# Local attention: probabilities divided before they are transposed, sums from the exponentials, outputs made transposed

### What is the reference?

```python
def local_attention(q, k, v):
    ...
    bk, bv = (look_around(bk), look_around(bv))
    ...
    sim = jnp.einsum('bhwid,bhwjd->bhwij', bq, bk)
    ...
    sim = jnp.where(mask, -jnp.finfo(sim.dtype).max, sim)
    attn = jax.nn.softmax(sim, axis=-1)
    out = jnp.einsum('bhwij,bhwjd->bhwid', attn, bv)
    return out.reshape(b, h, n, d)

def _layer(x, wqkv, qs, ksc, wo, lg, lb, w1, b1, w2, b2):
    ...
    q = l2norm(q) * qs
    k = l2norm(k) * ksc
    q, k = rotary_xpos(q, k)
    o = local_attention(q, k, v)
    o = o.transpose(0, 2, 1, 3).reshape(b, n, INNER)
    x = x + o @ wo
    ...
```

### Which lines change?

The exponentials also give out their row sums. VectorE takes the reciprocals of these and divides the probabilities (128 x 1024 for a half) ahead of their transposition by TensorE. The values' product changes sides: the values are the loaded weights and the transposed probabilities stream through, so that the outputs come out transposed in the form the projection wants. The transposition of the outputs, their division, and the column of ones in the values are gone. One small maximum with a constant on VectorE becomes a tensor_tensor with a constant tile. The orders of TensorE, ScalarE and VectorE within a step are new; the second half's transposition of probabilities and its values move to the next step.

```diff
-        wv = sb("wv", [P, 2, 3, WH, WD + 1])
+        wv = sb("wv", [P, 2, 3, WH, WD])
         wnegmax = sb("wnegmax", [P, NT, 2, HP])
         wbias = sb("wbias", [P, NT, 2, HP])
         winv = sb("winv", [P, NT, 2, HP])
+        wsum = sb("wsum", [P, NT, 2, HP])
+        least = sb("least", [P, NT * WH])
         wprobs = sb("wprobs", [P, NT, 2, HP, 2 * WIN])
         wpT = sb("wpT", [P, NT, 2, HP, P])
-        on = sb("on", [P, NT, INNER])
         woT = sb("woT", [P, NT, HP, P])
 
...
+
+        def window_pipeline(eng, step):
+
+            for i in range(-1, NB + 2):
+                step(i, lambda s: 0 <= i - s < NB)
...
+            def add_halves(t, a, n, m):
+                pool.wait_ge(S(f"c_rot{t}{a}"), n + 1)
+                tt(rot[:, t, a], rot[:, t, a], rot2[:, t, a], ALU.add).then_inc(S(f"c_rs{t}{a}"), 1)
+
+            def key_norms(n, m):
                 pool.wait_ge(S("c_ss"), at("c_ss", 2 * n + 1))
+
+                if seen(n):
+                    pool.wait_ge(S("c_kn"), at("c_kn", 2 * n))
                 tt(k_rn[:], wss[:, 1], neg_half[:, 0:NT * WH], ALU.pow).then_inc(S("c_krn"), 1)
+
...
+            def step(i, on):
...
+                do(add_halves, 0, 1, 1)
+                do(add_halves, 0, 0, 1)
+                do(key_norms, 0)
+                do(norm_keys, 0)
+                do(add_halves, 0, 1, 0)
+                do(add_halves, 0, 0, 0)
+                do(query_norms, 0)
...
-        def head_out(t):
-
-            return unit_ps[t][:, :, 0:HP * (WD + 1)].rearrange("p r (h d) -> p r h d", h=HP)
-
...
-            def probs_T(t, n):
-                pe.wait_ge(S(f"c_exp{t}"), at(f"c_exp{t}", n + 1))
+            def probs_T(t, n, m):
+                pe.wait_ge(S(f"c_norm{t}"), n + 1)
                 for r in range(2):
                     for hp in range(HP):
                         last = tr(unit_ps[t][:, r, P * hp:P * hp + P], wprobs[:, t, r, hp], ident[:])
                 last.then_inc(S(f"c_pT_ps{t}"), 1)
 
-            def values(t, n, par):
+            def values(t, n, m):
+
                 pe.wait_ge(S(f"c_pT{t}"), at(f"c_pT{t}", n + 1))
                 if t == 0:
                     pe.wait_ge(S("c_v0"), n + 1)
                 else:
                     pe.wait_ge(S("c_v1"), at("c_v1", n + 1))
                     pe.wait_ge(S("c_vm"), 32 * (n + 1))
-                for r in range(2):
-                    for hp in range(HP):
-                        for j in range(2):
-                            tokens = ((0, 0), (2, 1))[t][j]
-                            last = mm(head_out(t)[WIN * j:WIN * j + WIN, r, hp], wpT[:, t, r, hp, WIN * j:WIN * j + WIN],
-                                      wv[:, par, tokens, 2 * hp + r], start=True, stop=True, skip_group_check=True,
-                                      tile_position=(0, WIN * j))
+                for hp in range(HP):
+                    for j in range(2):
+                        tokens = ((0, 0), (2, 1))[t][j]
+                        for r in range(2):
+                            c0 = P * hp + WIN * j
+                            last = mm(unit_ps[t][WD * r:WD * r + WD, 0, c0:c0 + WIN], wv[:, m, tokens, 2 * hp + r],
+                                      wpT[:, t, r, hp, WIN * j:WIN * j + WIN], start=True, stop=True, skip_group_check=True,
+                                      tile_position=(0, WD * r))
                 last.then_inc(S(f"c_pv{t}"), 1)
 
-            def out_T(t, n):
-                pe.wait_ge(S(f"c_on{t}"), at(f"c_on{t}", n + 1))
-                for hp in range(HP):
-                    last = tr(unit_ps[t][:, 0, P * hp:P * hp + P], on[:, t, P * hp:P * hp + P], ident[:])
-                last.then_inc(S(f"c_oT_ps{t}"), 1)
-
-            def project(t, n):
+            def project(t, n, m):
                 pe.wait_ge(S(f"c_oT{t}"), at(f"c_oT{t}", n + 1))
                 for hp in range(HP):
                     last = mm(unit_ps[t][:, 1, 0:D], woT[:, t, hp], wo[:, hp],
                               start=(hp == 0), stop=(hp == HP - 1), skip_group_check=True)
                 last.then_inc(S(f"c_y{t}"), 1)
 
...
-            def step(i, par, on):
-                ahead, front, core, last = on
-                n, nf, no, cp = base + i - 1, base + i, base + i - 2, 1 - par
-                if front:
-                    hidden_T(nf, par)
-                if last:
-                    project(0, no)
-                    out_T(1, no)
-                if core:
-                    score(0, n, cp)
-                if front:
-                    qk(nf, 1, 1, par)
-                    qk(nf, 0, 1, par)
-                if last:
-                    project(1, no)
-                if front:
-                    qk(nf, 1, 0, par)
-                if core:
-                    score(1, n, cp)
-                if front:
-                    qk(nf, 0, 0, par)
-                if core:
-                    probs_T(0, n)
-                if front:
-                    val(nf, 0, par)
-                if core:
-                    values(0, n, cp)
-                if front:
-                    val(nf, 1, par)
-                if core:
-                    out_T(0, n)
-                    probs_T(1, n)
-                if front:
-                    heads_T(nf, 1)
-                if core:
-                    values(1, n, cp)
-                if front:
-                    heads_T(nf, 0)
+            def step(i, on):
+                def do(what, s, *args):
+                    if on(s):
+                        what(*args, base + i - s, (base + i - s) % 2)
+
+                do(hidden_T, 0)
+                do(probs_T, 2, 1)
+                do(score, 1, 0)
+                do(qk, 0, 1, 1)
+                do(qk, 0, 0, 1)
+                do(values, 2, 1)
+                do(qk, 0, 1, 0)
+                do(val, 0, 1)
+                do(project, 2, 1)
+                do(qk, 0, 0, 0)
+                do(score, 1, 1)
+                do(val, 0, 0)
+                do(probs_T, 1, 0)
+                do(values, 1, 0)
+                do(heads_T, 0, 1)
+                do(heads_T, 0, 0)
+                do(project, 1, 0)
...
-            def softmax(t, n, par):
+            def softmax(t, n, m):
                 act.wait_ge(S(f"c_bias{t}"), at(f"c_bias{t}", n + 1))
                 for r in range(2):
                     for hp in range(HP):
                         h = 2 * hp + r
                         last = nc.scalar.activation(wprobs[:, t, r, hp], unit_ps[t][:, r, P * hp:P * hp + P], ACT.Exp,
-                                                    bias=wbias[:, t, r, hp:hp + 1], scale=q_rn[:, par, t, h:h + 1])
+                                                    bias=wbias[:, t, r, hp:hp + 1], scale=q_rn[:, m, t, h:h + 1],
+                                                    accum_out=wsum[:, t, r, hp:hp + 1])
                 last.then_inc(S(f"c_exp{t}"), 1)
 
-            def probs_out(t, n):
+            def probs_out(t, n, m):
                 act.wait_ge(S(f"c_pT_ps{t}"), at(f"c_pT_ps{t}", n + 1))
                 copy(wpT[:, t].rearrange("p r h q -> p (r h q)"),
                      unit_ps[t].rearrange("p r k -> p (r k)")).then_inc(S(f"c_pT{t}"), 1)
 
-            def out_T(t, n):
-                act.wait_ge(S(f"c_oT_ps{t}"), at(f"c_oT_ps{t}", n + 1))
+            def values_out(t, n, m):
+                act.wait_ge(S(f"c_pv{t}"), at(f"c_pv{t}", n + 1))
                 copy(woT[:, t].rearrange("p h q -> p (h q)"), unit_ps[t][:, 0]).then_inc(S(f"c_oT{t}"), 1)
 
...
-                copy(wv[:, par, t, :, 0:WD], front_bank[t][:].rearrange("p (h d) -> p h d", h=WH)).then_inc(S(f"c_v{t}"), 1)
...
+                copy(wv[:, m, t], front_bank[t][:].rearrange("p (h d) -> p h d", h=WH)).then_inc(S(f"c_v{t}"), 1)
...
+            def hidden_out(nf, m):
+                act.wait_ge(S("c_xT"), nf + 1)
+                copy(hT[:, m], front_bank[3][:, 0:T]).then_inc(S("c_hT"), 1)
+
+            def step(i, on):
+                def do(what, s, *args):
+                    if on(s):
+                        what(*args, base + i - s, (base + i - s) % 2)
+
+                do(hidden_out, 0)
+                do(probs_out, 2, 1)
+                do(square, 0, 1, 1)
+                do(square, 0, 0, 1)
+                do(values_out, 2, 1)
+                do(softmax, 1, 0)
+                do(val_out, 0, 1)
+                do(square, 0, 1, 0)
+                do(square, 0, 0, 0)
+                do(val_out, 0, 0)
+                do(probs_out, 1, 0)
+                do(softmax, 1, 1)
+                do(values_out, 1, 0)
+                do(heads_out, 0, 1)
+                do(heads_out, 0, 0)
...
-                v.tensor_scalar(wss[:, a], wss[:, a], LINE_EPS2, None, ALU.max).then_inc(S("c_ss"), 1)
-
...
-            def divide(t, n):
-                dve.wait_ge(S(f"c_pv{t}"), at(f"c_pv{t}", n + 1))
-                v.reciprocal(winv[:, t], head_out(t)[:, :, :, WD]).then_inc(S(f"c_inv{t}"), 1)
```

(192 more changed lines are left out.)

3 lines of the change are left out of this document (1 added, 2 removed).

### Where does the old version spend its time?

How to read it: one execution, slowest core, us unless ns; L and a number is a source line. 1 busy time by engine, 2 the same in 40 slices (tenths; PEclk the granted TensorE clock), 3 DMA queues, 4 the chain that set the end, 5 groups by cost and what they waited for, 6 DMA issues and landing times.

```text
span 2859.6 us, 101497 instructions
## 1 busy us (share of the span) xinstructions
PE 2626.7 (92%) x42498; PEld 1801.8 (63%) x42498; DVE 1796.9 (63%) x3986; ACT 1634.0 (57%) x3364; POOL 1269.3 (44%) x941
## 2 busy tenths in 40 slices
PE   5999999989999999986999999998979999999799
PEld 3566666655555655553666666666846666666577
DVE  4577777752355555541777777765747777777576
ACT  1355555552354544542777777773337777777533
POOL 4454444530000000002777777752347777777344
PEclk9999999995799999995999999999989999999899
DMA  1000000000011111101111111112321111111144
GB/s 32 20 24 25 26 26 26 26 26 11 23 34 34 36 34 35 35 24 52 35 38 39 38 39 37 36 32 70 94 64 39 39 39 39 38 39 39 30 118 110
DMA packets 233941, 114.41 MB, mean 40 GB/s; under 512 B 90768, under 2 KB 223952, under 8 KB 233488
## 3 DMA queue, kind: packets, MB, share of 16 engines
q1 hardware_dynamic: 216080, 99.53, 13.3%
q10 hardware_dynamic: 17408, 8.39, 1.0%
HBM read 60.41 MB, written 29.36 MB: 31 GB/s over the span
## 4 chain that ended last, share of the span: by engine, by line
PE 79%; ACT 6%; DMA 6%; issue 4%; POOL 1%; SPq 1%; DVE 1%; POOLq 0%; ACTq 0%; DVEq 0%
PE nat L698 12%; PE bank L758 6%; DMA hs<-h_d 6%; PE nat L996 5%; ACT wpT L1309 5%; PE nat L982 4%; PE t_ps L1022 4%; PE nat L691 4%; PE bank L1022 4%; PE nat L1010 4%; PE nat L973 4%; PE t_ps L705 3%; PE bank L831 3%; PE bank L874 3%; PE nat L1004 2%
## 5 line engine op out<-in xcount | busy, mean ns | idle before, releaser
L1172 ACT ACTIVATE pT<-t_ps 128x1024 f32<-128x1024 f32 (+3 forms) x512 | 360.2, 703 | 544.6 <-PE t_ps L705 544.6
L1424 DVE TENSOR_REDUCE negmax<-nat 128x4 f32<-128x1024 f32 (+3 forms) x512 | 418.8, 823 | 353.4 <-PE nat L698 349.9
L591 POOL TENSOR_TENSOR rot<-rot 128x512 f32<-128x512 f32 x256 | 323.5, 1274 | 334.6 <-DVE rot L1626 327.5
L698 PE MATMUL nat<-kT,qT 32*64 32x256 f32 (+1 forms) x8192 | 434.2, 322 | 1.9 <-issue 1.9
L705 PE MATMUL t_ps<-qT,kT 32*64 32x256 f32 (+1 forms) x8192 | 433.0, 321 | 0.7 <-issue 0.7
L1303 ACT ACTIVATE wprobs<-nat,wbias,q_rn 128x128 f32<-128x128 f32 x1024 | 371.2, 476 | 4.7 <-DVE wbias L1653 4.7
L527 POOL TENSOR_TENSOR rstd<-vare,neg_half 128x2 f32<-128x2 f32 x64 | 44.9, 701 | 663.7 <-DVE vare L1474 663.7
L698 PEld LDWEIGHTS nat<-kT,qT 32*64 32x64 f32 x8192 | 255.8, 137 | 66.8 <-issue 14.2
L705 PEld LDWEIGHTS t_ps<-qT,kT 32*64 32x64 f32 x8192 | 255.4, 137 | 11.8 <-issue 9.8
L1648 DVE TENSOR_REDUCE wnegmax<-nat 128x8 f32<-128x1024 f32 x128 | 155.9, 1218 | 118.8 <-PE nat L973 118.8
L691 PE MATMUL nat<-tri,ident_bf 64*64 64x128 bf16 x2048 | 160.2, 231 | 58.3 <-issue 46.8
(11 more groups left out here) (164 smaller groups left out, 5723.8 us busy)
## 6 DMA issues: line engine op xcount, KB each, us to landing
wv<-wv SPq DMA_DIRECT2D x128, 130.0 KB, 2.3
hx<-h_d SPq DMA_DIRECT2D x96, 128.0 KB, 2.6
x_d<-res SPq DMA_DIRECT2D x64, 128.0 KB, 2.2
h_d<-hy SPq DMA_DIRECT2D x64, 128.0 KB, 1.8
hs<-h_d SPq DMA_DIRECT2D x96, 64.0 KB
xt<-in_x SPq DMA_DIRECT2D x32, 128.0 KB, 2.2
qT<-negmax_T SPq DMA_DIRECT2D x256, 4.0 KB
xr<-in_x SPq DMA_DIRECT2D x32, 128.0 KB, 2.1
```

The costliest lines, as they stand in the source:

```text
L591: tt(rot[:, t, a], rot[:, t, a], rot2[:, t, a], ALU.add).then_inc(S(f"c_rs{t}{a}"), 1)
L698: return mm(query_bank(r)[QC * j:QC * j + QC, keys * k:keys * k + keys], qT[W * r:W * r + W, n % QDEPTH, g, QC * c:QC * c + QC], kT[W * r: ...
L1172: nc.scalar.activation(pT[:, n % 2, p0:p0 + 4 * qs].rearrange("p (r s) -> p r s", r=2), key_ps[:, :, 0:2 * qs], ACT.Exp).then_inc(S("e"), 1)
L1424: v.tensor_reduce(negmax[:, 2 * rp:2 * rp + 2, :, c], query_ps[:, 2 * rp:2 * rp + 2, 0:2 * keys].rearrange("p r (k s) -> p r k s", k=2), a ...
```

### How fast was the old version?

| what | value |
|---|---|
| time, median of 3 runs | 2860.37 us (2852.54 to 2867.33) |
| the profiled execution's own time, its span | 2861.43 us, 2859.6 us |
| busy share of the span: TensorE, VectorE, ScalarE, GpSimd | 92%, 63%, 57%, 44% |
| granted TensorE clock, mean | 0.959 |
| exponentials of the local attention, both layers | 1024 instructions, 371.2 us busy |
| chain that ended last, by engine | PE 79%, ACT 6%, DMA 6%, issue 4% |

### Did it help?

The edit cost 2.8% of the run time.

The changed kernel takes 2936.19 us (median of 4 runs, 2929.81 to 2941.57) against 2856.45 us of the kernel before in the same set (2842.31 to 2867.33): a ratio of 1.0281, 95% interval 1.0229 to 1.0333. It is slower by about 80 us.

What follows compares the result with a forecast made beforehand. The prediction took ScalarE, at 17.5 us an item, as the new bound in place of TensorE. With little idle the item takes 17.6 us, 0.46 less than 18.06; times 64 is 29 us: 2831 us, 80% range 2780 to 2930.

Steps and rivals of the forecast that it cites:

- The price of a read: ScalarE's sixteen exponentials an item writing their sums: 0.2 us each, estimated between nothing and 0.34, so 3.2 us an item.
- TensorE's floor of 16.9 us: TensorE's pace per local-attention item once eight transpositions of divided outputs go, up to 1.25 us less an item.
- ScalarE's 17.5: ScalarE's work per local-attention item, about 14.3 us plus 3.2 for the sums; becomes the bound, just under the old pace.
- off the path: VectorE's two divisions of 1024 columns, at most 1.22 us each, add about 1.1 us an item without setting the pace.
- The strongest way to the other side: Each sum's read waits for its exponential's end, 0.3 us each; ScalarE holds 19.1 us, about 2930 us; slower 0.32.
- The gain from TensorE's lighter load: Removing TensorE's eight output transpositions alone makes a floor of about 16.9 us an item, 74 us less in all.

### Why was the prediction wrong?

The forecast was 2831 us, faster, with 2780 to 2930 as range; the kernel takes 2936 us.

**What moved the time is the reading of the sums out of the exponentials.** With all sums left out and everything else of the change in place the kernel took 2843.8 us, 92 us less than with them and 0.5% less than the kernel before; with the sums added alone to the kernel before it took 2935.9 us, 74 us more than that kernel beside it. Either way the reads account for the slowdown of 80 us, all of it or nearly. What a read costs depends on where it stands, as the next parts show. The new orders are not the cost: with the same arithmetic in the old orders of the engines the kernel took 3226.4 us, 290 us more. No run left out the reads and the division together, so what the division costs where there are no reads was not measured.

**The price of a read was too high in the sum, 0.2 us.** It was taken from the middle of a range without a row. The trace has an exponential's turn (start of one to start of the next) at 0.344 us before and 0.437 after, so a read costs 0.09 us, sixteen of them 1.5 us an item and not 3.2. By the prediction's own way of adding up, the right price would have moved the forecast still further down, away from what was measured: ScalarE 15.8 us an item (256 tokens, 64 items in the two layers), under TensorE's 16.9. So this error did not cause the miss; it hid part of it.

**The step that failed is the one that took the item's time from the fullest engine.** The prediction compared loads: TensorE's floor of 16.9 us, ScalarE's 17.5, and took the larger with a little idle time. TensorE's load did fall as forecast, to 16.3 us an item, but the item takes 18.89 us (18.06 before), because a circle of dependences across four engines sets it: the eight exponentials of the item's first half of 128 tokens with their reads (3.67 us), VectorE from the reciprocal through the division and the maxima to the first rotation (4.85), GpSimd's two additions of the rotated halves (2.56), TensorE from the queries' transposition to the second half's values (7.33), and a copy on ScalarE ahead of the next exponentials (0.48). With the first half's sums left out alone, on the circle, the kernel took 2893.8 us; with the second half's left out alone, the same load but beside it, it took 2940.3 us. Load cannot tell these two apart, place does.

**That the division was "off the path" was wrong for the same reason.** It was priced rightly (1.23 us for 1024 columns against at most 1.22), VectorE is not full, 150 of 200 us, and TensorE does not wait for the quotient itself: it transposes the first half's at 1612.56, 0.12 us after the division's end and straight from other work. But the division stands between the first half's exponentials and the maxima and rotations that GpSimd and TensorE wait for. With the reciprocals and the division left out and the sums kept the kernel took 2895.1 us, 41 us less. The gains of single cuts do not add up: a second circle, through the second half's exponentials with their reads, holds the item at 18.47 us as soon as the first alone is relieved. So the first half's sums gave 42 us alone and the second half's none, but both together gave 92.

**The strongest way to the other side had the number and not the mechanism.** It gave 2930 us for a ScalarE with 19.1 us of work an item. ScalarE is busy 164 of 200 us after the change, and taking eight reads from it gave nothing where they lay beside the circle.

**Where the 68 us between the two profiled spans (2859.6 and 2928.0) lie.** 0.82 us in 62 steady steps is 51 us. Eleven items took 20.1 us where the others took 18.9, some 13 us; TensorE's granted clock over each of the eleven was 0.92 of full, as it fell to half for a stretch, and 1.00 over the others. The remaining 4 us lie outside these steps. The prediction had no term for the clock.

**The gain from TensorE's lighter load came to little.** Forecast as 74 us for a kernel without further bounds; with the sums left out only some 17 us were left (2843.8 against 2860.4). TensorE's work fell from 17.4 to 16.3 us an item, but its waits grew from 0.6 to 1.6 us, as the new order makes it wait 1.10 us an item between a transposition and the values that need its copy.

### What carries over to other kernels?

When a change takes work from the fullest engine of a software pipeline, do not take the new pace from the next fullest engine. Follow, in the timeline of one item, each wait back through the engines until it closes on itself one item later, and price the change on that circle; a small instruction that is repeated on it can cost more than the transpositions that it saves, as sixteen reads an item did here against eight transpositions. To tell load from place by experiment, take the same work away once on the circle and once beside it.

### What did the runs show of the hardware?

**A sum from an exponential is an instruction of its own.** The row of this instruction, which reads the sum out, says 0.2 us, and it adds 0.09 us to the turn of a 128x128 exponential, in every run that has it (2.75 against 3.49 or 3.50 us for eight). The Trainium skill, page "ScalarE: Activation LUTs", section "What ACT_TABLE_LOAD costs", has an ACTIVATE with immediate scale and bias at 186 ns + 0.833 ns per column and about 93 ns more for each per-partition pointer; for 128 columns and two pointers that is an estimate of 479 ns. The trace agrees for the exponential without its read: a mean of 476 ns in the kernel before. The same place lets neighbours overlap by about 93 ns, which would make a turn of 386 ns; the trace has 344 ns, and the measurement decides.

**A tiny product on VectorE waited for GpSimd.** The second half's bias, 128x8, takes 0.94 us in the changed kernel and 0.17 us in the first half, and it lies on the circle. It begins at 1613.61 and ends at 1614.55. GpSimd's row of that time, after:

```profile
1612.49 2.04 POOL L606 TENSOR_TENSOR kn<-rot,k_rn 128x512 f32<-128x512 f32 x2
```

GpSimd ends at 1614.53, and VectorE 0.02 us behind it. In the run without the division, where the first of these two products ends near 1614.0, the bias takes 0.55 us and ends at 1614.05. The Trainium skill, page "SBUF — State Buffer", section "Who interferes with whom", says that a VectorE instruction with two inputs in SBUF contends with a GpSimd instruction that reads SBUF, that the ports they share are an exclusive lock, and that the order of issue decides who blocks. The rows of the bias agree. Those of the division do not: with 1024 columns and also two inputs in SBUF, it ran beside GpSimd's power of 16 columns (1609.50 to 1612.41) and took its 1.22 us all the same; there the measurement decides. No run here took the contention away by itself, so its share of the time, at most the 0.77 us an item that the bias is longer, is read from rows and not shown by an experiment.

**The clock fell in the steady stage, right behind the long waits.** TensorE after, in one of the slow items:

```profile
1652.48 1.15 PE L1009 MATMUL nat<-wpT,wv 128*64 128x64 f32 x32 [1.10 <-ACT wpT L1301]
1654.87 1.73 PE L1053 MATMUL bank<-ident,kn 128*128 128x128 f32 x8 [1.25 <-DVE rot L1614]
1656.39 1.91 PE L1053 MATMUL t_ps<-ident,rot 128*128 128x128 f32 x8
```

Right behind waits of 1.10 and 1.25 us the transpositions take 1.73 and 1.91 us for 1.06 and 1.09 in other items; the granted clock of 1650 to 1658 us is 0.82, a mean over stretches at the full 2.4 GHz and at 1.2. With 18.47 us an item and those waits at 1.10 and 0.24 (the division left out) the clock stayed at full through the first layer's steady stage. Not every item with the long waits fell: the mean granted clock was 0.92 in eleven of the steady items and 1.00 in the rest.
